# A two-layer relational graph network: where the small TensorE blocks of an edge tile stand

### Which function is being tuned?

```python
def _rgcn_layer(h, basis, comp, loop_w, bias, src, dst, etypes, enorm):
    hsrc = h[src]
    coef = comp[etypes]
    msg = jnp.zeros_like(hsrc)
    for b in range(basis.shape[0]):
        msg = msg + coef[:, b:b + 1] * (hsrc @ basis[b])
    msg = msg * enorm
    agg = jax.ops.segment_sum(msg, dst, num_segments=h.shape[0])
    return agg + bias + h @ loop_w
...
h = jax.nn.relu(_rgcn_layer(h, basis1, comp1, loop_w1, bias1, src, dst, etypes, enorm))
h = jax.nn.relu(_rgcn_layer(h, basis2, comp2, loop_w2, bias2, src, dst, etypes, enorm))
h = h + h_init
...
h = jnp.maximum(_layernorm(x, axis=-1), 0.0)
x = x + _L0_gnn_ref(h, ...)
```

### What was edited?

On TensorE all three small blocks of a tile stand behind bank 2, in the order loop-weight product, duplicate product, transposes. On VectorE the low half of the message of the tile before is made ahead of the first combination, in every tile. On ScalarE the high half of that message is made directly behind the start of the sum, and the high half of the next tile's rows ahead of the copy of the loop-weight product. No instruction is added or removed.

```diff
@@ TensorE, edge tiles @@
-                            if l == 0 and b == 0 and ran(t, ET):
-                                loop_product(t, k % 2)
-                            if b == 1 and ran(t + 1, ET):
-                                transpose_edges(l, t + 1, (k + 1) % TE, it + (k + 1) // TE)
-                            last_tile = isinstance(t, int) and t == ET - 1
-                            if b == (1 if last_tile else 3) and ran(t - 1, ET):
-                                if not (l == 1 and isinstance(t, int) and t == ET):
+                            if b == 2:
+                                if l == 0 and ran(t, ET):
+                                    loop_product(t, k % 2)
+                                if ran(t - 1, ET) and not (l == 1 and isinstance(t, int) and t == ET):
                                     combine_duplicates(t - 1, (k - 1) % 2)
+                                if ran(t + 1, ET):
+                                    transpose_edges(l, t + 1, (k + 1) % TE, it + (k + 1) // TE)
@@ ScalarE, edge tiles @@
                 for t in range(ET + 1):
-                    if t == ET - 1:
-                        hi_msg(t - 1)
                     if t < ET:
                         start_e(t)
+                    if t > 0 and not (l == 1 and t == ET):
+                        hi_msg(t - 1)
                     if t == ET - 1 and l == 1:
                         magg_e(t - 1)
                         for q in range(2):
                             h0_c(0, q, q)
-                    if t > 0 and t != ET - 1 and not (l == 1 and t == ET):
-                        hi_msg(t - 1)
+                    if t + 1 < ET:
+                        hi_e(t + 1)
                     if l == 0 and t < ET:
                         keep_pre(t)
-                    if t + 1 < ET:
-                        hi_e(t + 1)
                     if l == 0 and t + 2 < ET:
                         std_e(t + 2)
                     if t > 0 and not (l == 1 and t >= ET - 1):
@@ VectorE, edge tiles @@
-                        if final:
+                        if before:
                             lo_messages(t - 1, 1 - s)
-                            if t == ET - 1 and l == 0:
+                            if final and t == ET - 1 and l == 0:
                                 count_e(t - 1, 1 - s)
                                 detour_e(t - 1)
                                 index_e(t - 1)
                         if here:
                             combine(t, s, 1)
-                        if before and not final:
-                            lo_messages(t - 1, 1 - s)
                         if next2:
                             measure_e(t + 2, (k + 2) % TE, it + (k + 2) // TE)
```

### What does the profiler show before the change?

How to read it: one execution, slowest core, us unless ns; L and a number is a source line. 1 busy time by engine, 2 the same in 40 slices (tenths; PEclk the granted TensorE clock), 3 DMA queues, 4 the chain that set the end, 5 groups by cost and what they waited for, 6 DMA issues and landing times.

```text
span 2315.1 us, 50013 instructions
## 1 busy us (share of the span) xinstructions
PE 2258.6 (98%) x13524; PEld 1993.8 (86%) x13524; DVE 1936.4 (84%) x5819; ACT 1138.3 (49%) x2664; POOL 1275.9 (55%) x996
## 2 busy tenths in 40 slices
PE   6999999999999979999999999999999999999997
PEld 5787888888888868888888888889999999999997
DVE  6787887778887777777777777779999999999999
ACT  4333333333333322222222222237888888888886
POOL 3223665544444334444444444436888888888887
PEclk9999999999999989999999999999999999999999
DMA  9998787766543334444444445446878777887884
GB/s 346 388 402 237 222 233 216 219 211 214 164 119 88 76 78 91 91 89 90 90 89 91 91 91 145 90 89 236 278 275 285 276 277 282 281 275 280 286 276 160
DMA packets 187649, 452.42 MB, mean 195 GB/s; under 512 B 23864, under 2 KB 95320, under 8 KB 187560
## 3 DMA queue, kind: packets, MB, share of 16 engines
q1 hardware_dynamic: 134568, 396.21, 48.9%
q0 software_dynamic: 50272, 52.68, 15.0%
q10 hardware_dynamic: 2720, 2.62, 0.4%
HBM read 259.02 MB, written 192.42 MB: 195 GB/s over the span
## 4 chain that ended last, share of the span: by engine, by line
PE 31%; DVE 24%; issue 8%; DMA 1%; DVEq 0%; ACT 0%; POOLq 0%; SPq 0%; ACTq 0%
PE psM L629 29%; DVE cst L1216 6%; DVE dst_row L1190 6%; DVE psM L1181 5%; DVE dst_row L1199 3%; DVE psS L1225 2%; PE psT L579 1%; DVE loB L915 1%; DVE loA L915 1%; DVE cnr L1207 1%; PE psS L592 1%; PE psS L590 0%; DMA agg<-magg,sidx 0%; DVE cnr L1210 0%; DVEq L242 0%
## 5 line engine op out<-in xcount | busy, mean ns | idle before, releaser
L1018 DVE SCALAR_TENSOR_TENSOR xg<-psM,cw,xg 128x256 f32<-128x256 f32 x1568 | 684.7, 478 | 313.3 <-PE psM L629 311.4
L629 PE MATMUL psM<-basis_hi,hiA 128*128 128x512 f32 x1960 | 790.1, 403 | 7.2 <-DVE loA L915 7.2
L629 PE MATMUL psM<-basis_lo,hiA 128*128 128x512 f32 x1960 | 769.3, 393 | 0.0
L629 PE MATMUL psM<-basis_hi,loA 128*128 128x512 f32 x1960 | 768.7, 392 | 0.0
L498 POOL DMA_INDIRECT agg<-magg,sidx x136 | 217.1, 1596 | 526.6 <-ACT magg L796 473.3
L629 PEld LDWEIGHTS psM<-basis_hi,loA 128*128 128x128 f32 x1960 | 369.4, 188 | 84.0
L629 PEld LDWEIGHTS psM<-basis_hi,hiA 128*128 128x128 f32 x1960 | 369.7, 189 | 71.7 <-ACT basis_hi L721 4.5
L629 PEld LDWEIGHTS psM<-basis_lo,hiA 128*128 128x128 f32 x1960 | 371.7, 190 | 61.5
L765 ACT ACTIVATE xg<-psM,cw 128x256 f32<-128x256 f32 x392 | 165.0, 472 | 343.8 <-DVE xg L1144 230.0
L556 POOL TENSOR_TENSOR xg<-dst_row,xg 128x512 f32<-128x512 f32 x194 | 252.1, 1299 | 124.7 <-DVE dst_row L1199 124.6
L549 POOL TENSOR_TENSOR xg<-xg,b_bc 128x512 f32<-128x512 f32 x196 | 253.7, 1295 | 8.1 <-issue 8.1
(11 more groups left out here) (102 smaller groups left out, 4365.0 us busy)
## 6 DMA issues: line engine op xcount, KB each, us to landing
xg<-in_x_dram SPq DMA_DIRECT2D x196, 512.0 KB, 5.5
agg<-agg_init SPq DMA_DIRECT2D x194, 512.0 KB
basis_raw<-agg SPq DMA_DIRECT2D x98, 512.0 KB, 6.5
dst_row<-agg SPq DMA_DIRECT2D x98, 512.0 KB, 4.1
out_dram<-xg SPq DMA_DIRECT2D x97, 512.0 KB, 4.8
pre_e<-xg SPq DMA_DIRECT2D x98, 128.0 KB
xg<-pre_e SPq DMA_DIRECT2D x98, 128.0 KB, 3.4
dst_row<-in_dst_dram SPq DMA_DIRECT2D x10, 625.0 KB, 12.4
```

Source lines behind the costliest of these rows:

```text
L629: last = pe.matmul(psM[b][:], h[:, k % 2, kh * P:(kh + 1) * P], w[:, kh, b * W2:(b + 1) * W2], start=(n == 0), stop=(n == 3 * KH - 1))
L1018: dve.scalar_tensor_tensor(out=acc[:, s, j], in0=psM[b][:, j * D:(j + 1) * D], scalar=cw[:, s, n + 2:n + 3], in1=acc[:, s, j], op0=ALU.mul ...
```

### How fast was the old version?

| what | before |
|---|---|
| time, median of 3 (lowest to highest) | 2323.07 us (2321.76 to 2324.3) |
| the profiled execution, its span | 2317.06 us, 2315.1 us |
| mean granted clock of TensorE | 0.992 |
| PE busy, PEld busy | 2258.6 us (98%), 1993.8 us (86%) |
| DVE, ACT, POOL busy | 1936.4 us (84%), 1138.3 us (49%), 1275.9 us (55%) |
| 60 to 750 us (first layer): PE, DVE, ACT busy | 684.02, 543.20, 260.51 of 690 us |
| 800 to 1440 us (mostly second layer): PE, DVE, ACT busy | 626.88, 486.75, 169.58 of 640 us |

### Faster or slower?

Run time stayed within half a per cent, down by 0.46%.

The changed kernel takes 2311.69 us (median of 6, 2308.3 to 2314.6) against 2323.68 us of the kernel before (median of 6, 2321.76 to 2324.61): a ratio of 0.9954, 95% interval 0.9944 to 0.9964, about 12 us faster.

What follows compares the result with a forecast made beforehand. The prediction took TensorE to bound the edge tiles; moving its small blocks summed to about zero per tile and most slack elsewhere stayed, giving 2321 us, range 2312 to 2330 us.

Steps and rivals of the forecast that it cites:

- the likeliest case: Whole kernel: TensorE's sum per tile about zero, time 2321 us; chance 0.47 of staying within 0.2%.
- TensorE bounds the tiles: Edge tiles: a first-layer tile takes 8.07 us, its matmuls following each other without a recorded gap.
- a small block costs no more than its own columns: TensorE, inserted 256-column blocks: six loop products take 0.71 us, 0.118 us each; matmuls beside them keep about 0.23 us.
- the sum on TensorE is about zero: TensorE, each tile: every instruction is kept and only moved, so about zero change per tile.
- the 0.22 us that was read: TensorE, two transposes: some 0.22 us of the 0.45 us they take with the matmul behind them.
- The way to faster: Tiles on TensorE: fewer borders between blocks save up to 0.05 us in each of 196, to 2313 us; chance 0.31.
- the other engines' slack stays: VectorE's low half of edge rows: transposes come about 1.6 us later, yet most of its 1.7 us slack stays.
- The message halves: ScalarE and VectorE: message halves come earlier than their new reader needs them by over 1 us.
- The ends of the two layers: Ends of both layers: they hang on the last tile's duplicate product, which hardly moves.
- The way to slower: First layer: gathers start 1.6 us later, VectorE stalls, low-half waits grow some 7 us, to 2330 us; chance 0.22.

### Why the time came out at the edge of the range, and the likeliest case failed

- **That TensorE bounds the tiles, and that a small block costs no more than its own columns.** The first half held: what TensorE's tile lost, the time lost. The second half is the step that failed. The likeliest case said that the sum on TensorE is about zero and the time 2321 us; the measured 2311.69 us lies 0.3 us below the low end of its range of 2312 to 2330 us (the kernel before took 2323.68 us beside it, 0.6 us more than the 2323.07 us known to the forecast). It had read the matmuls beside a small block as "about 0.23 us" each, from rows rounded to 0.01 us. Undisturbed they step 226.7 ns; the five behind a small block of products of 256 columns step 228 to 236 ns, 27 ns too much in all, and the block's own two or six products take 7.6 ns less than 120 ns each would; so such a block costs 20 ns on balance. Transposes alone cost 273 ns, not the 0.22 us that was read: the reading ended with the first matmul behind them, and nine more matmuls of that train followed.
- **The main cause.** The two duplicate products and the two transposes of a tile now stand side by side on TensorE, and the train of longer matmul steps that follows a small block has three steps behind the two in the second layer, where trains of five and of ten stood behind each alone. With the two put together behind bank 3 instead, the block and the train had the same steps in the second layer (half the gain was lost there one bank on, behind a low half that came late), so standing together is what counts and not the bank. With only this moved (other engines in their new order, loop product behind bank 0 in both kernels), tiles fell from 8073.5 to 8007.0 ns and from 7333.5 to 7267.0 ns, and the time went from 2322.5 to 2308.26 us. 66.5 ns times 196 tiles is 13.0 us. The changed kernel also puts the loop product at the head of the first layer's block; with it there the train behind the transposes has ten steps again and the tile takes 8020.3 instead of 8007.0 ns, which costs 13.3 ns in each of 98 tiles, 1.3 us. The balance of 11.7 us is close to the measured gain of 12.0 us; against the later median of 25 executions of the kernel before, 2321.29 us, the gain is 9.6 us.
- **The way to faster that was named** (fewer borders between blocks, up to 0.05 us in each of 196 tiles, 2313 us) had the size about right, 0.053 and 0.067 us, and the cause too wide. The 0.05 us was read from no row, so that it fits is luck. The number of borders alone does not set the gain: with the loop product as a block of its own the first layer's tile is shorter, not longer.
- **That the other engines' slack stays.** The outcome was right, the way to it not in all. With the new order of ScalarE and VectorE alone the ratio is 1.0008 (0.9998 to 1.0017). The forecast measured the slack of the low half of the edge rows up to its first reader, 1.7 us; the program waits for it earlier, at bank 0's first matmul, and there the slack was 1.26 us. It grew to 1.73 us: the transposes came 1.6 us later, as forecast, yet the low half did not follow and ended 0.5 us earlier in the tile (medians, first layer). The message halves were to be ready over 1 us ahead of their reader; the low half was 1.7 us ahead in the first layer and 0.95 us in the second. The ends of the two layers, said to hardly move, took 1.8 and 1.0 us more in the two profiled executions.
- **The way to slower** (later transposes, so later gathers, and 7 us more of waits for the low half). In the changed kernel's profiled execution these waits did grow as this way had it, from 7.2 to 15.6 us, by one 10.2 us stall: VectorE waited 12.2 us for rows whose gather took 9.4 us to land, where the same rows were read 2.9 us behind the issue in the kernel before. In the tiles ahead of the stall VectorE also came to a tile's rows 22.3 to 23.4 us behind their gather, where it was 25.0 us, so less room was left. The kernel with the loop product behind bank 0 has a stall of 9.9 us at the same tile and still took 2308.26 us, and the kernel with the transposes first has no such wait over 4.1 us. The medians show no such loss, and one profile a kernel can't tell whether the change makes the stall longer; this stays open.
- **What stays open beneath the cause** is why the train of longer steps has the length it has. The Trainium skill, page "TensorE: Matmul & The Clock Gate", section "LDWEIGHTS (loading the stationary operand)", gives a load of P weight columns as P / 1.2 ns, an estimate of 107 ns for 128 columns. In the trace the first transpose steps 108.3 ns, near it, which would suit a weight load that a transpose of 128 columns is too short to hide; but the profile records a load at 0.19 us, and no run isolated one, so this is not shown. The Trainium skill, section "Back-to-back issue gap" of that page, gives 216 ns for a matmul of 512 columns by its formula for isolated ones and 131 ns in a sustained stream of weight loads and matmuls; here the steady step is 226.7 ns, and the measurement decides.

### What carries over to other kernels?

When TensorE is never idle, compare the steps from start to start of equal matmuls, averaged over many tiles to a nanosecond: here most of the cost of a small block lay in the matmuls behind it, and rows rounded to 0.01 us hid it. In a kernel like this one, try transposes beside other short products before trying anything on engines that have slack, and measure each order of the block: here the best order differed between two layers (transposes first with eight short products behind them, transposes last with two).

### What did the runs show of the hardware that was not expected?

- With a granted clock of 1.00 in both stretches averaged, a matmul of 512 columns steps 226.7 ns in steady flow and mostly 228 to 242 ns in the train of steps behind a small block. The trains of five or more steps that no other block cuts short end alike to 0.4 ns (235.9, 228.3, 232.5, 230.9 ns); the shortest, behind both blocks together, ends with the last two of these.
- In the kernel where a wait was met 0.34 us ahead of its matmul, six longer steps followed, 33 ns in all (second layer), with no idle time in the trace; where it was met 1.26 us or more ahead none did. That the wait is the cause was not tried by itself.
- The same two transposes cost, beyond the undisturbed steps of everything around them, 273 ns alone, 227 ns behind two products of 256 columns, 260 ns behind eight or ahead of two, and 234 ns ahead of eight.
